# A macaron block (expert FFN, attention, expert FFN) on one core: one block for the whole program, input rows loaded with the constants, filler products in the router, projections spread by single chunks, own places for shift rows

## What was changed

The whole program becomes one block. Each engine counts up a semaphore of its own at the end of a stage and waits for those of the others at the start of the next; VectorE clears the semaphores of the stage before at that point. The loads of the input rows stand behind those of the constants, ahead of the first FFN stage. In the router TensorE gets products whose result nothing reads (`keep_clock`): one behind each digit but the last, and one to three at four other places. In the attention stage a projection handles one chunk of 128 rows instead of two, at listed steps, into the bank that the running query block doesn't use; the turned outputs have four places instead of two, and the shift rows eight instead of two. The diff is given without the change of indentation that the single block brings, so kept lines may stand further in than new ones.

```diff
 class Core:
     def __init__(self, nc, ctx):
-        self.sems = None
+        self.ended, self.times = {}, {}
+        self.handles, self.sems = [], None
+        self.block = ctx.enter_context(nc.Block())
...
     def start(self, eng, me):
+        for other, times in self.earlier.items():
+            if other != me:
+                eng.wait_ge(self.ended[other], times)
         for handle, by in self.handles:
             if by == me:
                 eng.sem_inc(handle, START)
+        if me == "dve":
+            left = sorted(h.num for h, _ in self.last)
+            while left:
+                n = 1
+                while n < len(left) and left[n] == left[0] + n:
+                    n += 1
+                eng.sem_clear(range(left[0], left[0] + n))
+                left = left[n:]
+
+    def end(self, eng, me):
+        if me not in self.ended:
+            self.names += 1
+            self.ended[me] = self.ctx.enter_context(self.nc.semaphore(f"ended_{me}_{self.names}"))
+        self.times[me] = self.times.get(me, 0) + 1
+        eng.sem_inc(self.ended[me], 1)

     @contextmanager
     def phase(self):
-        with ExitStack() as self.sems:
-            self.handles = []
-            yield
-            with self.nc.Block() as block:
-                @block.vector
-                def _(dve):
-                    left = sorted(h.num for h, _ in self.handles)
...
-                        dve.sem_clear(range(left[0], left[0] + n))
+        self.last, self.handles, self.earlier = self.handles, [], dict(self.times)
+        self.freed, self.sems = self.sems, self.ctx.enter_context(ExitStack())
+        yield
+        if self.freed is not None:
+            self.freed.close()
...
@@ ffn, load_constants and attend, each
-        with nc.Block() as block:
+        block = core.block
...
+            core.end(sp, "sp")
...
@@ ffn, sync engine
-                if x_dram is not None:
-                    for blk in range(NB):
-                        sp.dma_start(X[:, blk * CPB:(blk + 1) * CPB, :],
-                                     x_dram[blk * BLK:(blk + 1) * BLK, :].rearrange("(c p) d -> p c d", p=P)
-                                     ).then_inc(x_loaded[blk], 16)
...
@@ ffn, tensor engine
+            spare = b2[:, 0:2, :].rearrange("p e c -> p (e c)")
+
+            def keep_clock(n):
+                for _ in range(n):
+                    pe.matmul(ps[5][:, :], same[:, :], spare, start=True, stop=True)
...
                 m.then_inc(s["probs_turned"], 1)
+            keep_clock(1)
                 for i in range(DIGITS):
                     pe.wait_ge(s["counted"], START + i + 1)
                     pe.matmul(turn[1][:, 0:3], same[:, :], cnt[:, :], start=True, stop=True
                               ).then_inc(s["total_ready"], 1)
+                if i + 1 < DIGITS:
+                    keep_clock(1)
...
                 m.then_inc(s["ranked"], 1)
+            keep_clock(2)
...
-                for e in range(2):
-                    compact(e)
-                    slot_values(e)
+            compact(0)
+            slot_values(0)
+            keep_clock(3)
+            compact(1)
+            slot_values(1)
                 turn_gathered(0)
+            keep_clock(2)
...
@@ load_constants, sync engine, behind the loads of the constants
+            for blk in range(NB):
+                sp.dma_start(X[:, blk * CPB:(blk + 1) * CPB, :],
+                             x_dram[blk * BLK:(blk + 1) * BLK, :].rearrange("(c p) d -> p c d", p=P)
+                             ).then_inc(x_loaded[blk], 16)
...
@@ attend
+JOB_STEPS = (((2, 6), (2, 6, 10), (2, 6, 10, 14)), ((2, 5), (2, 5, 8, 10), (2, 4, 7, 9, 12, 14)))
...
-    rounds = [(g, q, half) for g in range(1, NG, 2) for q in range(QB) for half in range(2)]
-    hosts = [min(g * QB + (q + 1 if q < QB - 1 else q + 2), NG * QB) for g, q, half in rounds]
-    hosted = [[n for n, h in enumerate(hosts) if h == blk] for blk in range(NG * QB + 1)]
-    banks = [half if hosts[n] == NG * QB else int(q == 1) for n, (g, q, half) in enumerate(rounds)]
+    jobs = [(g, q, c) for g in range(1, NG, 2) for q in range(QB) for c in range(CPB)]
+    places = {}
+    for g in range(NG):
+        for q in range(1, QB):
+            for t in JOB_STEPS[g == NG - 1][q - 1]:
+                n = len(places)
+                if n < len(jobs) and jobs[n][0] * QB + jobs[n][1] < g * QB + q:
+                    places[n] = (g * QB + q, first_step[g * QB + q] + t)
+    hosted = [[n for n, (h, _) in places.items() if h == blk] for blk in range(NG * QB)]
+    hosted.append([n for n in range(len(jobs)) if n not in places])
+    def region(n):
+        if n not in places:
+            return ps[n % CPB][:, 0:C]
+        return ps[7 - places[n][0] % 2][:, 0:C]
...
-        ot, yo = (on_work(n, [P, 2, BLK]) for n in ("o_turned", "yo"))
+        ot, yo = on_work("o_turned", [P, 2, BLK]), on_work("yo", [P, QB, BLK])
...
-                    sp.dma_start(m_dram[b * H:(b + 1) * H, n:n + BLK], mrow[64:64 + H, i % 2, :].bitcast(F32)
+                sp.dma_start(m_dram[b * H:(b + 1) * H, n:n + BLK], mrow[16 * (i - i % 2):16 * (i - i % 2) + H, i % 2, :].bitcast(F32)
...
                 def shifts(i):
-                    act.wait_ge(m_stored[i % 2], START + 16 * (i // 2))
                     act.wait_ge(s["stats_ready"], START + i + 1)
-                    act.activation(mrow[64:64 + H, i % 2, :], statp[64:64 + H, :], ACT.Identity,
+                act.activation(mrow[16 * (i - i % 2):16 * (i - i % 2) + H, i % 2, :], statp[64:64 + H, :], ACT.Identity,
                                    bias=off[64:64 + H, :]).then_inc(s["m_out"], 1)
...
@@ attend, tensor engine
-                        pe.wait_ge(s["added"], START + users(blk % 2, sum(len(m) for m in hosted[:blk])))
+                    pe.wait_ge(s["added"], START + sum(len(m) for m in hosted[:blk]))
...
                 def project(n):
-                    g, q, half = rounds[n]
+                g, q, c = jobs[n]
                     pe.wait_ge(s["yo_ready"], START + g // 2 * QB + q + 1)
-                    if q == QB - 1 and g + 1 < NG:
-                        pe.wait_ge(s["o_read"], START + (g + 1) * QB + 1)
-                    pe.wait_ge(s["added"], START + users(banks[n], n))
-                    for c in range(2):
-                        at = (2 * half + c) * P
-                        m = pe.matmul(ps[6 + banks[n]][:, c * C:(c + 1) * C], yo[:, q % 2, at:at + P],
-                                      wp[:, g % GPB // 2, :], start=True, stop=True)
-                    m.then_inc(s["projected"], 1)
+                if n in places:
+                    pe.wait_ge(s["o_read"], START + places[n][0])
+                    pe.wait_ge(s["added"], START + n)
+                pe.matmul(region(n), yo[:, q, c * P:(c + 1) * P], wp[:, g % GPB // 2, :], start=True, stop=True
+                          ).then_inc(s["projected"], 1)
                 def follow(t):
                     weighted(t)
-                    blk = max(k for k in range(NG * QB) if first_step[k] <= t)
-                    for i, n in enumerate(hosted[blk]):
-                        if t == first_step[blk] + 2 + 2 * i:
+                for n, (_, step) in places.items():
+                    if step == t:
                             project(n)
...
@@ attend, vector engine
-                        c = (g // GPB * QB + q) * CPB + 2 * half
+                    x = X[:, (g // GPB * QB + q) * CPB + c, :]
                         dve.wait_ge(s["projected"], START + n + 1)
-                        x = X[:, c:c + 2, :].rearrange("p c d -> p (c d)")
-                        dve.tensor_tensor(x, x, ps[6 + banks[n]][:, :], ALU.add).then_inc(s["added"], 1)
+                    dve.tensor_tensor(x, x, region(n), ALU.add).then_inc(s["added"], 1)
```

More of the change, by code:

```diff
@@ L264, in ffn @@
     NIDX = 4
-    x_loaded = [core.sem("x_loaded", "sp") for _ in range(NB)]
-    xT_copied = [core.sem("xT_copied", by) for by in ("act", "act" if x_dram is not None else "dve")]
+    xT_copied = [core.sem("xT_copied", by) for by in ("act", "act" if x_loaded is not None else "dve")]
     w_small, ws_loaded = core.sem("biases_loaded", "sp"), core.sem("ws_loaded", "sp")
@@ new lines, in _, with gather, scatter @@
+        @block.gpsimd
+        def _(pool):
+            core.start(pool, "pool")
+            pool.memset(ws[:, :, :], 0.0).then_inc(s["ws_padded"], 1)
+            if x_loaded is not None:
+                pool.wait_ge(s["xn_stored"], START + 16 * PARTS)
+                pool.wait_ge(copied, START + 16)
+            else:
+                pool.wait_ge(rows_kept, 2 * 16 * NB)
+            def gather(e):
+                pool.wait_ge(s["idx_ready"], START + e + 1)
+                if e >= 2:
+                    pool.wait_ge(s["xg_turned"], START + e - 1)
+                for k in range(SC):
+                    pool.indirect_dma_start(
+                        out=xg[:, e % 2, k, :], out_offset=None, in_=xn_dram,
```

(179 more changed lines are left out.)

1757 lines of the change are left out of this document (787 added, 970 removed).

## The computation

```python
# x: (2, 2048, 256) float32; H = 16 heads of 16; E = 8 experts, F = 1024
def reference(x, W_qkv, b_qkv, W_proj, b_proj, Ws, bs, W1, b1, W2, b2):
    ffn = lambda u: _L0_ffn_ref(u, Ws, bs, W1, b1, W2, b2)
    x = x + 0.5 * ffn(_layernorm(x))
    x = x + _L0_attn_ref(_layernorm(x), W_qkv, b_qkv, W_proj, b_proj)
    return x + 0.5 * ffn(_layernorm(x))

def _L0_ffn_ref(x, Ws, bs, W1, b1, W2, b2):
    xf = x.reshape(N, D)                     # N = 4096 rows
    route_prob = softmax(xf @ Ws + bs).T
    route_vals, routes = top_k(route_prob, N // E)      # each expert picks 512 rows
    h = gelu(einsum('ekd,edf->ekf', xf[routes], W1) + b1[:, None, :])
    out = (einsum('ekf,efd->ekd', h, W2) + b2[:, None, :]) * route_vals[..., None]
    return zeros((N, D)).at[routes.reshape(-1)].add(out.reshape(-1, D))

def _L0_attn_ref(x, W_qkv, b_qkv, W_proj, b_proj):
    q, k, v = heads(x @ W_qkv + b_qkv)       # rotary embedding on q and k
    att = softmax(causal(q @ k.T / sqrt(16)))
    return (att @ v) @ W_proj + b_proj
```

## The kernel as it stood

| | us |
|---|---|
| median of 3 runs | 1370.99 (1368.54 to 1371.25) |
| profiled execution, its own time | 1371.33 |
| its span in the profile | 1369.6 |
| ScalarE, exponentials, 640 of them | 512.3 busy, 963 ns each |
| TensorE, scores (line 1406) | 244.0 busy |
| TensorE, weighted values (line 1422) | 303.6 busy |

### Its profile

How to read it: one execution, slowest core, us unless ns; L and a number is a source line. 1 busy time by engine, 2 the same in 40 slices (tenths; PEclk the granted TensorE clock), 3 DMA queues, 4 the chain that set the end, 5 groups by cost and what they waited for, 6 DMA issues and landing times. The chain is left out here.

```text
span 1369.6 us, 20299 instructions
## 1 busy us (share of the span) xinstructions
PE 1133.3 (83%) x7616; PEld 668.9 (49%) x7616; DVE 670.5 (49%) x1510; ACT 874.0 (64%) x1164; POOL 372.2 (27%) x421
## 2 busy tenths in 40 slices
PE   3427999994579859999999999999996625999996
PEld 2225988984335413333333333333332414898895
DVE  5577777752578810321114221111254577777762
ACT  4503556551448659899999999999995211645642
POOL 0004566551100211312121212121210004456652
PEclk9756999997779969999999999999998755999998
DMA  6801354442535979514342425242131401445532
GB/s 232 307 0 45 110 138 112 121 78 54 166 118 192 180 208 190 75 20 55 40 63 32 59 36 65 30 64 31 49 137 58 160 0 31 114 103 139 128 80 25
DMA packets 81547, 131.67 MB, mean 96 GB/s; under 512 B 7208, under 2 KB 61192, under 8 KB 78088
## 3 DMA queue, kind: packets, MB, share of 16 engines
q1 hardware_dynamic: 68456, 110.36, 32.2%
q0 software_dynamic: 12992, 20.00, 8.4%
HBM read 88.06 MB, written 42.21 MB: 95 GB/s over the span
## 5 line engine op out<-in xcount | busy, mean ns | idle before, releaser
L1302 ACT ACTIVATE probs<-psum 128x1024 f32<-128x1024 f32 (+3 forms) x640 | 512.3, 963 | 37.5 <-PE psum L1406 35.5
L1422 PE MATMUL psum<-probs,v_ones 128*32 128x512 f32 (+3 forms) x2560 | 303.6, 546 | 3.1 <-POOL probs L1212 2.5
L1406 PE MATMUL psum<-q_rows,k_rows 49*128 49x512 f32 (+3 forms) x1280 | 244.0, 442 | 13.6 <-ACT probs L1302 10.6
L1406 PEld LDWEIGHTS psum<-q_rows,k_rows 49*128 49x128 f32 x1280 | 111.4, 186 | 264.8 <-ACT probs L1302 243.0
L1212 POOL TENSOR_SCALAR_AFFINE_SELECT probs<-probs 128x256 f32<-128x256 f32 x256 | 110.1, 436 | 471.8 <-ACT probs L1302 468.8
L411 POOL DMA_INDIRECT xg<-xn_dram,idx x64 | 119.6, 1868 | 309.1 <-DVE idx L815 294.4
L491 ACT ACTIVATE hT<-psum,b1T 128x512 f32<-128x512 f32 x128 | 88.1, 688 | 160.0 <-PE psum L645 159.9
L1557 DVE STREAM_TRANSPOSE o_turned<-psum 128x512 f32<-128x512 f32 x32 | 22.9, 716 | 299.9 <-PE psum L1422 299.9
L643 PE MATMUL psum<-weights_upper,hT_upper 128*128 128x256 f32 x512 | 145.5, 284 | 0.0
L644 PE MATMUL psum<-weights_rest,hT_upper 128*128 128x256 f32 x512 | 144.0, 281 | 0.0
L645 PE MATMUL psum<-weights_upper,hT_rest 128*128 128x256 f32 x512 | 143.9, 281 | 0.0
(11 more groups left out here) (195 smaller groups left out, 1481.5 us busy)
## 6 DMA issues: line engine op xcount, KB each, us to landing
room<-in_L_ffn_W_dram SPq DMA_DIRECT2D x32, 1024.0 KB, 5.8
qk_dram<-qk_parts SPq DMA_DIRECT2D x16, 1024.0 KB, 6.5
q_rows<-qk_dram SPq DMA_DIRECT2D x42, 256.0 KB
k_rows<-qk_dram SPq DMA_DIRECT2D x42, 256.0 KB
X<-in_L_attn_x_dram SPq DMA_DIRECT2D x8, 512.0 KB, 7.7
xn_dram<-room SPq DMA_DIRECT2D x4, 1024.0 KB, 4.3
x_dram<-X SPq DMA_DIRECT2D x1, 4096.0 KB, 16.8
X<-x_dram SPq DMA_DIRECT2D x8, 512.0 KB, 5.7
```

The source lines that it names most:

```text
L1302: act.activation(pr_[:, n % RING_P, :, c0:BLK], src[:, n % RING_S, :, c0:BLK], ACT.Exp, scale=SCALE).then_inc(s["expd"], 1)
L1406: m = pe.matmul(ps[2 * (n % RING_S) + tl][:, c0:BLK], kr[g % 2][rows, pr, kt * P:(kt + 1) * P], qr[g % 2][rows, pr, q * BLK + c0:(q + 1) * ...
L1422: m = pe.matmul(ps[6 + blk % 2][32 * j:32 * j + 32, c0:BLK], va[:, b * TC + kt, (h0 + j) * VW - HS * (g % 2):(h0 + j) * VW - HS * (g % 2) ...
```

## Measured

New time over old: 0.9878, so faster.

| | before | changed |
|---|---|---|
| median, us | 1371.12 (1368.54 to 1372.04) | 1354.84 (1350.79 to 1355.36) |
| ratio | | 0.9878, 95% interval 0.9854 to 0.9901 |
| span of the profiled execution, us | 1369.6 | 1352.6 |

The change takes 16 us off, 1.2%. The forecast was 1321 us, a gain of 50 us, with a range that ended at 1342: the kernel took 34 us more than forecast.

A forecast was written before the change was run, and what follows sets the result against it. It took the softmax stage (ScalarE's exponentials and TensorE nearly equally loaded) and the router's serial VectorE-TensorE search, occurring twice, to carry the time: 1371 - 16 - 11 - 14 - 5 - 4 = 1321 us, range 1305 to 1342.

The forecast's parts named there:

- The block ends, forecast minus 4: Between stages, over the whole program: block ends and clears were to give minus 4 us.
- The shift rows, forecast minus 11: Softmax stage: own places remove waits of 13.7 and 2.6 us, but the statistics product between still has to come; minus 11.
- The spread projections, forecast minus 16: Softmax stage: 32 two-chunk projections cause nearly all of ScalarE's 35.5 us; 64 half-length bursts, partly absorbed by the score ring; minus 16.
- The fillers, forecast minus 14: Router search: fillers fit the idle 2.09 us and hold full clock; 8 us per stage, 16 for two, counted as 14.
- The input loads, forecast minus 5: Program start: first statistics waited 6.13 us for input rows; loading with the constants gives 5 us back.

## Looking back

### Why the gain was 16 us and not 50

The main cause of the 16 us is the single block together with the own places of the shift rows. The single block alone took the kernel from 1369.9 to 1361.9 us. Putting the shift rows back into two places that wait for their stores cost the changed kernel 6 us by the ratios to the kernel before (0.9922 against 0.9878, with intervals that touch), and by the traces 8.5 us on the way from the attention stage's first instruction to the first exponential. The rest of the change cancels: with the projections undone the time was 1354.2 us, and without the fillers 1353.1, against 1354.8; each of these ratios is known to about 0.3%, 4 us.

**The block ends, forecast minus 4: too small.** The direction was right and the size was off: the single block alone gave 8 us. Where a stage ends in scatters, the way from the last scatter's issue to the next stage's first instruction fell from 10.7 to 4.4 us, in the full change and with the block alone. In the profile of before, GpSimd's wait of 9.1 us there was put down to its own sequencer and not to a DMA; in the changed kernel 2.8 us remain, put down to the scatter. The forecast gave no row for its 4 us.

**The shift rows, forecast minus 11: too large by 3.** The wait of 13.7 us for the earlier store went, and the last shift row came 11.6 us sooner after the stage's start. But the first exponential came only 7.9 us sooner, because the next thing on ScalarE waits for the store of the query and key rows, which had been covered before: 5.7 us. The step left out the wait behind the one removed.

**The spread projections, forecast minus 16: this step failed.** It put nearly all of the 35.5 us that ScalarE waited for scores down to the 32 two-chunk projections, at 1.1 to 1.3 us each. Counted in the timeline of before, from 500 us on, 23.3 us stood within 3 us behind a projection, in 30 gaps; the other 10.3 us, most of them early in the stage, had no projection just ahead of them. The change left 14.1 us of the 23.3. The stretch from the first exponential to the last fell from 546.8 to 541.4 us. Three of five traces with spread projections, this one among them, show an interruption of TensorE of about 2 us at one place in it, with steps at half clock behind; in the other two (without fillers, and with two fillers a digit) the stretch is 535.8 and 538.7 us, 8 to 11 less than before, though the second has a stop of 1.7 us elsewhere. Then the way from the last exponential to the second FFN stage's first instruction grew by 6.2 us, from 16.2 to 22.4: the last listed projection stood so late that the statistics of its query block ran on VectorE ahead of the last head outputs. With the last block's projections moved to earlier steps this way fell to 16.8 us. The forecast looked at the projections' effect on ScalarE and not at what VectorE does behind each of them. With this part of the change undone the kernel took 1354.2 us, the same as with it.

**The fillers, forecast minus 14: this step failed in its larger part.** The forecast was that one filler a step fits at either clock, which it does (2.05 us in a step that stays at 2.68), and that it would bring full clock, which it doesn't: the clock stayed at 0.50 through the digits of both searches, 15 in each. The search took 38.3 us from its first count to its last, before and after. Two fillers a digit, tried in a single execution, raised the clock within the first pair and took the step to 2.47 us. What the fillers did give came behind the search, from the longer runs of them ahead of the first expert, whose products start at full clock (the first 24 took 398 ns each instead of 515 in the first FFN stage without fillers): by the traces the two FFN stages together are 4 to 6 us shorter than without fillers, where the forecast had 8 for this part and 8 for the search. The Trainium skill, page TensorE: Matmul & The Clock Gate, section Part 1: The HAM clock gate, puts it so: "the default state is throttled, and activity releases the throttle", with 1.2 and 2.4 GHz as the two states. The two levels are those of the traces, 0.50 and 1.00, and the rise within the first pair of fillers agrees. The search with one filler a digit does not: TensorE worked in it for 9.31 us of ten and stayed at 0.50, and there the measurement decides.

**The input loads, forecast minus 5: this step failed.** The loads were issued at 1.80 us instead of 7.44, and the first statistics came at 12.82 instead of 11.76; with the single block alone and the loads where they were they came at 10.18, so the move itself cost 2.6 us. SyncE needed 8.77 us to issue the eight loads, its end of the first stage was counted behind them, and every engine waits for every other at a stage's start. With the end counted ahead of the loads the first statistics came at 8.16 us, and together with the last projections at earlier steps the kernel took 1344.5 us, 9 us less than the changed kernel by the ratios (0.9812 against 0.9878). The forecast saw the early transfer and not the new wait that the same diff hung behind it.

By the spans of the two profiled executions: up to the first statistics +1.0, first FFN -2.3, its end -6.3, shift rows -7.9, exponentials -5.4, behind them +6.2, second FFN -3.4, end of the program +1.1, in all -17.0.

### What to carry to other kernels

When stages meet by counts instead of block ends, count an engine's end where its consumers' needs end, not where its program ends: an engine that only has loads left to issue holds all the others. Behind every wait that a change takes away look for the next one on the same engine, and when work is moved in one engine's order, look at what another engine does on its arrival; a job spread to the last steps of a stage lands on the tail. A clock filler is judged by the granted clock in its own stretch, not by the busy time that it adds.

### What the runs showed of the hardware that was not expected

- The end of a block behind indirect DMA scatters cost 6.3 us beyond the scatter's landing (9.1 against 2.8 us of waiting on GpSimd). Behind a stage that ends in plain stores the same step, from the end of the last store's issue to GpSimd's next instruction, took 1.3 us with the block end and 0.2 without.
- One filler product behind each digit product left TensorE at 0.50 of its clock for the 38 us of the search, though it was at work for nearly all of it; with two the clock was 1.00 from the first pair on, and a step took 2.47 instead of 2.68 us. Which property of the step decides stays open.
- SyncE took 8.77 us to issue eight loads of 512 KB, about 1.1 us each, and 7.53 us in the kernel before, so issuing is itself a stretch of the timeline.
- A single wait of 1.9 to 2.2 us of TensorE in the middle of the softmax stage, with the half clock behind it, cost ScalarE 4.3 us of idle time in the changed kernel; it stood at the same instruction in three of eight traces, and a fourth had one of 1.7 us elsewhere. Ahead of all four a 16 KB packet of the instruction queue took 1.6 to 1.9 us, and TensorE went on 1.4 to 1.9 us after its end; that it waited for instructions is likely and not shown, as most packets as slow pass without a stop.
